# Reordering the programs of all four compute engines in a two-layer graph and mixture-of-experts kernel

**Profile.** The page is one execution under the profiler, slowest core; times in us unless marked ns, Lnnn a source line. Parts: engine busy times, 40 slices in busy tenths (PEclk is TensorE's granted clock), DMA queues, the critical chain, the costliest instruction groups (busy, mean ns, idle before and its releaser), DMA issues.

```text
span 124.9 us, 2483 instructions; the slowest of 8 cores (124.0 to 124.9 us)
## 1 busy us (share of the span) xinstructions
PE 118.7 (95%) x905; PEld 107.1 (86%) x905; DVE 80.6 (65%) x340; ACT 61.4 (49%) x117; POOL 19.6 (16%) x41
## 2 busy tenths in 40 slices
PE   5976999999999999999999999999999999999990
PEld 2366889999999999999897989999889889899990
DVE  0675889997593666784886498699588053055372
ACT  4040540657553694349766699052754334765200
POOL 5341013616500200030322000022030000000000
PEclk9999999999999999999999999999999999999999
DMA  3989999930000000000000000000000010000002
GB/s 89 193 190 309 304 338 321 325 136 0 5 0 0 0 3 5 0 3 0 5 0 0 0 0 0 5 0 0 0 0 8 0 37 5 0 0 19 28 0 84
DMA packets 4571, 7.53 MB, mean 60 GB/s; under 512 B 464, under 2 KB 3792, under 8 KB 4304
## 3 DMA queue, kind: packets, MB, share of 16 engines
q1 hardware_dynamic: 4272, 7.12, 19.1%
q10 hardware_dynamic: 288, 0.26, 0.7%
HBM read 6.86 MB, written 0.52 MB: 59 GB/s over the span
## 4 chain that ended last, share of the span: by engine, by line
PE 87%; DMA 6%; DVE 2%; SPq 1%; issue 1%; ACT 0%; DVEq 0%
PE wide_a L451 11%; PE wide_b L451 10%; PE up L330 10%; PE up L331 9%; PE up L332 9%; DMA adj_a<-in_adj 6%; PE wide_b L435 6%; PE wide_a L435 6%; PE up L424 3%; PE wide_a L373 3%; PE wide_a L495 3%; PE wide_b L495 3%; PE wide_b L373 3%; DVE xs_b L1109 2%; SPq L223 1%; PE wide_b L354 1%
## 5 line engine op out<-in xcount | busy, mean ns | idle before, releaser
L787 ACT ACTIVATE hid<-up,later 128x256 f32<-128x256 f32 (+1 forms) x64 | 36.3, 580 | 30.7 <-PE up L332 20.9
L451 PEld LDWEIGHTS wide_a<-raw_dn,hid 128*128 128x128 f32 x128 | 15.8, 192 | 0.6
L451 PE MATMUL wide_a<-raw_dn,hid 128*128 128x128 f32 x128 | 16.3, 275 | 0.0
L1109 DVE SCALAR_TENSOR_TENSOR xs_b<-wide_b,wsel_b,xs_b 128x128 f32<-128x128 f32 x30 | 8.5, 344 | 11.1 <-PE wide_b L451 11.0
L451 PEld LDWEIGHTS wide_b<-raw_dn,hid 128*128 128x128 f32 x120 | 14.6, 192 | 0.6
L451 PE MATMUL wide_b<-raw_dn,hid 128*128 128x128 f32 x120 | 15.0, 276 | 0.0
L276 POOL TENSOR_TENSOR rstd_a<-var_a,half 128x2 f32<-128x2 f32 x8 | 6.0, 748 | 32.7 <-DVE var_a L947 32.6
L1109 DVE SCALAR_TENSOR_TENSOR xs_a<-wide_a,wsel_a,xs_a 128x128 f32<-128x128 f32 x32 | 9.1, 343 | 2.4 <-PE wide_a L451 2.3
L276 POOL TENSOR_TENSOR rstd_b<-var_b,half 128x2 f32<-128x2 f32 x8 | 5.6, 697 | 27.5 <-DVE var_b L947 27.5
L435 PE MATMUL wide_b<-raw_0dn,hid 128*128 128x128 f32 x64 | 9.0, 277 | 0.0
L435 PE MATMUL wide_a<-raw_0dn,hid 128*128 128x128 f32 x64 | 8.9, 276 | 0.0
(11 more groups left out here) (229 smaller groups left out, 250.0 us busy)
## 6 DMA issues: line engine op xcount, KB each, us to landing
adj_a<-in_adj SPq DMA_DIRECT2D x2, 512.0 KB, 8.7
adj_b<-in_adj SPq DMA_DIRECT2D x2, 512.0 KB, 10.9
raw_up<-in_w1up SPq DMA_DIRECT2D x1, 1024.0 KB, 14.7
raw_dn<-in_w1dn SPq DMA_DIRECT2D x1, 1024.0 KB, 16.4
raw_0up<-in_w0up SPq DMA_DIRECT2D x1, 512.0 KB, 10.0
raw_0dn<-in_w0dn SPq DMA_DIRECT2D x1, 512.0 KB, 11.2
later<-in_later SPq DMA_DIRECT2D x1, 471.0 KB, 11.7
consts<-in_consts SPq DMA_DIRECT2D x1, 288.0 KB, 8.9
```

The lines of the kernel that those rows point to most:

```text
L451: return mm(summed_in(g, u // PER_E1, t), hid[:, n % HELD, at], raw_dn[:, u * D:(u + 1) * D], start=start, stop=stop, skip_group_check=True)
L787: act(hid[:, n % HELD, at], up[n % 2][:, at], func, bias=col(bias, u, u + 1)).then_inc(hid_ok, 1)
L1109: last = v.scalar_tensor_tensor(xs[g][:, t], summed_in(g, e, t), wsel[g][:, t, e:e + 1], xs[g][:, t], ALU.mult, ALU.add)
```

**Starting point.**

- time, median of 3 runs: 127.06 us (126.64 to 127.55)
- profiled execution, slowest core: span 124.9 us (all cores 124.0 to 124.9 us)
- TensorE matmul (PE) busy: 118.7 us, 95%
- VectorE (DVE) busy: 80.6 us, 65%
- ScalarE (ACT) busy: 61.4 us, 49%
- GpSimd (POOL) busy: 19.6 us, 16%
- chain that ended last: PE 87%, DMA 6%, DVE 2%
- PE idle ahead of an instruction, the two largest: 1.3 us behind a GpSimd memset at the start, 0.9 us behind the load of adj_a
- granted TensorE clock, mean by core: 0.997 to 1.000

**Computes.**

```python
def _L0_gnn_ref(x, adj, weight, bias):
    adj_norm = adj / (jnp.sum(adj, axis=-1, keepdims=True) + EPS)
    h_neigh = jnp.einsum('bnm,bmf->bnf', adj_norm, x)
    h_concat = jnp.concatenate([x, h_neigh], axis=-1)
    return relu(jnp.einsum('bnk,ko->bno', h_concat, weight) + bias)

def _L0_ffn_ref(x, router_w, router_b, W1, b1, W2, b2):   # 32 experts, hidden 32, one per node
    idx = jnp.argmax(xf @ router_w.T + router_b, axis=-1)
    h = relu(jnp.einsum('nd,ndh->nh', xf, W1[idx]) + b1[idx])
    return relu(jnp.einsum('nh,nhd->nd', h, W2[idx]) + b2[idx])

def _L1_gnn_ref(x, adj, mask, W, b, a1, a2, att_b):
    h = jnp.einsum('bni,di->bnd', x, W) + b
    logits = (h @ a1)[:, :, None] + (h @ a2)[:, None, :] + att_b
    att = jax.nn.sigmoid(logits) * adj * mask[:, :, None] * mask[:, None, :]
    att = att / (jnp.sum(att, axis=-1, keepdims=True) + 1e-08)
    return jnp.einsum('bij,bjd->bid', att, h) * mask[:, :, None]

def _L1_ffn_ref(x, gamma, beta, Wr, br, W1, b1, W2, b2):  # 8 experts, hidden 256, two per node
    xn = layernorm(x) * gamma + beta
    w = softmax of the two largest of (xn @ Wr + br), zero elsewhere
    for e in range(E):
        h = gelu(xn @ W1[e] + b1[e])
        y = y + (h @ W2[e] + b2[e]) * w[..., e, None]
    return y
```

**Modification.** The four compute engines' lists of calls are put in another order. The same calls with the same operands, loads, buffers and semaphore waits are there as before. The body of no function is changed. The diff, cut to the parts below:

```diff
--- before.py
+++ after.py
@@ -306,15 +306,15 @@
             inv_std(1, A, 0)
             inv_std(1, A, 1)
             bias_parts("b20", b20)
+            bias_parts("b21", b21)
             inv_std(1, B, 0)
-            bias_parts("b21", b21)
+            inv_std(1, B, 1)
             inv_std(2, A, 0)
-            inv_std(1, B, 1)
             inv_std(2, A, 1)
             inv_std(3, A, 0)
             inv_std(3, A, 1)
+            inv_std(2, B, 0)
             ratio(A)
-            inv_std(2, B, 0)
             inv_std(2, B, 1)
             inv_std(3, B, 0)
             inv_std(3, B, 1)
@@ -530,209 +530,209 @@
...
@@ -530,209 +530,209 @@
             gather0(A, 0)
             turn(0, B, 0)
             turn(0, B, 1)
+            gather0(A, 1)
             project0(B, 0)
             project_own(B)
-            gather0(A, 1)
+            project0(B, 1)
             turn(1, A, 0)
-            project0(B, 1)
+            gather0(B, 0)
             route0(A, 0)
-            gather0(B, 0)
+            turn(1, A, 1)
             gather0(B, 1)
             turn_choice0(A, 0)
             up_products(0)
-            turn(1, A, 1)
+            up_products(1)
             take_out(0)
-            up_products(1)
+            route0(A, 1)
+            score_weights()
             take_out(1)
-            route0(A, 1)
             up_products(2)
+            down0(0)
+            take_out(2)
             up_products(3)
-            take_out(2)
-            down0(0)
+            turn_choice0(A, 1)
+            take_out(3)
             down0(1)
-            down0(2)
-            take_out(3)
-            score_weights()
             up_products(4)
             take_out(4)
             up_products(5)
             take_out(5)
-            down0(3)
-            turn_choice0(A, 1)
+            down0(2)
             up_products(6)
             take_out(6)
-            down0(4)
             up_products(7)
...
             down1(32)
+            turn(2, B, 0)
             up_products(35)
-            turn(2, B, 0)
+            down1(33)
+            turn(2, B, 1)
+            project1(B, 0)
             up_products(36)
-            project1(B, 0)
-            turn(2, B, 1)
+            project1(B, 1)
             up_products(37)
+            up_products(38)
+            down1(34)
             turn_weights1(A)
-            project1(B, 1)
-            down1(33)
             first_score(B)
-            down1(34)
-            up_products(38)
+            down1(35)
+            down1(36)
+            down1(37)
             up_products(39)
-            down1(35)
+            up_products(40)
             gather1(B, 0)
             gather1(B, 1)
-            down1(36)
             gather1(B, 2)
             gather1(B, 3)
-            down1(37)
+            up_products(41)
+            up_products(42)
             down1(38)
-            up_products(40)
-            up_products(41)
             down1(39)
-            bias_products(A)
-            up_products(42)
-            down1(40)
-            down1(41)
-            down1(42)
-            turn(3, B, 0)
             up_products(43)
             up_products(44)
+            down1(40)
+            turn(3, B, 0)
+            down1(41)
+            bias_products(A)
             turn(3, B, 1)
...
-            up_products(62)
             down1(56)
             down1(57)
             down1(58)
+            down1(59)
             up_products(63)
-            down1(59)
             down1(60)
             down1(61)
             down1(62)
@@ -813,64 +813,65 @@
...
@@ -813,64 +813,65 @@
             neighbours(A, 1)
             whole(0, B, 0)
             whole(0, B, 1)
+            neighbours(B, 0)
+            neighbours(B, 1)
             up0_rounded(0)
-            neighbours(B, 0)
+            up0_rounded(1)
             whole(1, A, 0)
-            neighbours(B, 1)
-            up0_rounded(1)
             hi(1, A, 0)
+            whole(1, A, 1)
             choice0(A, 0)
-            whole(1, A, 1)
             activate(0)
             activate(1)
-            hi(1, A, 1)
             activate(2)
             activate(3)
+            hi(1, A, 1)
             activate(4)
             activate(5)
             choice0(A, 1)
             activate(6)
+            activate(7)
...
@@ -1151,106 +1151,106 @@
             layer_stats(0, A, 0)
             layer_stats(0, A, 1)
             normed(0, A, 0)
+            layer_stats(0, B, 0)
             normed(0, A, 1)
-            layer_stats(0, B, 0)
+            normed(0, B, 0)
             layer_stats(0, B, 1)
             own(A)
-            normed(0, B, 0)
             normed(0, B, 1)
             aggregated(A, 0)
             layer_stats(1, A, 0)
-            own(B)
+            aggregated(A, 1)
             normed(1, A, 0)
-            aggregated(A, 1)
             layer_stats(1, A, 1)
             up0_rest(0)
+            normed(1, A, 1)
             lo(1, A, 0)
             best_one(A, 0)
-            normed(1, A, 1)
-            aggregated(B, 0)
-            aggregated(B, 1)
             up0_rest(1)
+            own(B)
             best_one(A, 1)
             score_weights()
+            aggregated(B, 0)
             lo(1, A, 1)
+            aggregated(B, 1)
             layer_stats(1, B, 0)
             layer_stats(1, B, 1)
+            up1_rest(0)
             normed(1, B, 0)
+            up1_rest(1)
+            normed(1, B, 1)
             after_ffn0(A, 0)
             layer_stats(2, A, 0)
+            best_one(B, 0)
+            square_mask()
+            lo(1, B, 0)
             normed(2, A, 0)
-            up1_rest(0)
-            best_one(B, 0)
-            lo(1, B, 0)
-            normed(1, B, 1)
...
-            layer_stats(2, B, 0)
             lo(3, A, 1)
             best_gap(A)
+            after_ffn0(B, 1)
+            layer_stats(2, B, 1)
+            normed(2, B, 0)
+            normed(2, B, 1)
             best_two(A)
             two_weights(A)
-            up1_rest(1)
-            after_ffn0(B, 1)
-            normed(2, B, 0)
-            layer_stats(2, B, 1)
-            normed(2, B, 1)
+            scores_of(B)
             weight_parts(A)
-            scores_of(B)
+            hidden1(B)
             accumulate(A, 0)
-            hidden1(B)
-            up1_rest(2)
+            accumulate(A, 1)
             attention(B, 0)
             attention(B, 1)
-            up1_rest(3)
             attention(B, 2)
-            accumulate(A, 1)
+            accumulate(A, 2)
             attention(B, 3)
             attended_sums(B)
-            accumulate(A, 2)
...
+            lo(3, B, 0)
+            lo(3, B, 1)
+            best_gap(B)
             accumulate(A, 4)
-            normed(3, B, 1)
             accumulate(A, 5)
-            best_gap(B)
             best_two(B)
             two_weights(B)
-            lo(3, B, 0)
-            lo(3, B, 1)
+            weight_parts(B)
             accumulate(A, 6)
-            weight_parts(B)
+            accumulate(A, 7, range(0, HT))
             accumulate(B, 0)
-            accumulate(A, 7, range(0, HT))
             accumulate(B, 1)
+            accumulate(A, 7, range(HT, NT))
             add_biases(B)
             accumulate(B, 2)
             accumulate(B, 3)
-            accumulate(A, 7, range(HT, NT))
             accumulate(B, 4)
             accumulate(B, 5)
             accumulate(B, 6)
```

More of the change, by code:

```diff
@@ L559, in _ @@
             take_out(5)
-            down0(3)
-            turn_choice0(A, 1)
+            down0(2)
             up_products(6)
             take_out(6)
-            down0(4)
             up_products(7)
+            down0(3)
             take_out(7)
             up_products(8)
+            down0(4)
+            take_out(8)
+            up_products(9)
             down0(5)
-            take_out(8)
+            take_out(9)
+            up_products(10)
             down0(6)
+            take_out(10)
+            up_products(11)
             down0(7)
[L572 to L575, removed]
+            take_out(11)
+            up_products(12)
+            take_out(12)
             down0(8)
             turn(1, B, 0)
-            up_products(11)
-            take_out(11)
-            up_products(12)
-            down0(9)
[L582 to L587, removed]
+            up_products(13)
+            up_products(14)
+            take_out(13)
+            route0(B, 0)
+            take_out(14)
+            down0(9)
+            up_products(15)
             down0(10)
-            up_products(15)
+            take_out(15)
             down0(11)
             down0(12)
-            take_out(15)
             down0(13)
@@ L596, in _ @@
             turn_choice0(B, 0)
+            turn(2, A, 0)
             turn(1, B, 1)
             up_products(16)
+            take_out(16)
             up_products(17)
-            take_out(16)
+            project1(A, 0)
             take_out(17)
-            turn(2, A, 0)
+            up_products(18)
             route0(B, 1)
-            up_products(18)
```

(185 more changed lines are left out.)

3 lines of the change are left out of this document (1 added, 2 removed).

**Estimate beforehand.** The prediction took TensorE to bound the kernel from about 15 us to VectorE's closing sums at 120.36 us. Its head terms, -0.7 + 0.65 + 0.2 = +0.15 us, gave 127.2 us, range 126.3 to 128.3 us.

**After the run.** The edit saved 1.3% of the run time.

| | before | after |
|---|---|---|
| time, median | 127.09 us (126.64 to 127.55, 4 runs) | 125.39 us (125.32 to 125.72, 4 runs) |
| ratio, 95% interval | | 0.9869 (0.9842 to 0.9896) |
| spans of the profiled execution, all cores | 124.0 to 124.9 us | 122.9 to 123.5 us |
| first matmul of the first gather to the start of the last matmul, median of 8 cores | 111.02 us (110.92 to 111.36) | 109.41 us (109.31 to 109.54) |
| DVE, ACT, POOL busy | 80.6, 61.4, 19.6 us | 80.4, 62.1, 20.2 us |

What follows compares the result with a forecast made beforehand.

Steps and rivals of the forecast that it cites:

- the head: Loosely filled start of the kernel, the one part expected to move: -0.7 + 0.65 + 0.2 = +0.15 us.
- fills the gap at 13 us: Head, graph b's first projection at 13.44 us: graph a's second gather fills the waiting there, gain about 0.7 us.
- waits about 0.65 us for the normalized values: Head: graph a's normalized values come at about 16.8 us instead of 16.14, so TensorE waits about 0.65 us.
- 0.2 us more for the expert choice: Graph a's routing comes half a gather later, VectorE's serial expert choice ends no earlier: perhaps 0.2 us of waiting.
- in that stretch there is next to nothing to save: From about 15 to 120.36 us TensorE is busy almost without a break and no product is removed: nothing gained.
- The slower outcome that the prediction feared: Reordered TensorE steps meet unready VectorE results; three or four half-microsecond waits make 128.8 us; slower by over 1%: chance 0.20.

**Why the prediction was wrong.**

The prediction said: no change, 127.2 us, range 126.3 to 128.3 us. Measured: 125.39 us, ratio 0.9869 (0.9842 to 0.9896), so faster, and below the range.

**The main cause.** Between about 22 us and the last matmul TensorE bounds this kernel, but it did not run at its pace: the kernel before lost 2.31 us there, the changed kernel 0.70 us, in gaps of 0.05 to 0.26 us between the starts of matmuls (medians of 8 cores, each start compared with the usual distance for its shape). The difference, 1.61 us, is the whole of what the stretch from the first gather to the last matmul lost, 111.02 us before and 109.41 us after, and nearly the 1.70 us between the medians. The new lists have fewer calls that meet a result a little late (about 1.3 of the 1.61 us), and fewer places where a short bfloat16 product stands directly ahead of a float32 one that loses time behind it (0.34 us).

**What was near: the head.** It said that the second gather of graph a fills the gap at 13 us (0.7 us), that TensorE then waits about 0.65 us for the normalized values, and 0.2 us more for the expert choice, in sum +0.15 us. The trace shows the values at 16.71 us (16.8 forecast), and TensorE shown idle for 0.63 us ahead of them. At unit 0 the time lost since the first gather is the same in both kernels (1.20 and 1.19 us). The terms were not all as forecast. On the slowest core the filled gap gave 0.52 us and not 0.7, the wait for the values cost 0.66 us more than the one that stood there before, 0.21 us came at the second pair of transposes of graph a and not at the expert choice, and the sum left out a wait of 0.36 us ahead of graph a's first routing product that the kernel before had and the changed one has not: -0.52 + 0.66 + 0.21 - 0.36 = -0.01 us. With the head's lists put back in the changed kernel the time rose only to 125.79 us, and the trace puts that rise behind unit 0.

**The step that failed: "in that stretch there is next to nothing to save".** The sum put hidden waits in the dense stretch at nothing; they were worth 1.61 us. It rested on busy time of 10.00 in 10.00 us and on a chain that runs through TensorE. Neither can show the gaps. A matmul of 128 columns is drawn 0.28 us long and the next starts 0.112 us later, so up to 0.17 us between two of them is painted over, and a chain passes a gap as part of the piece ahead of it. The list of waits for TensorE showed 3.1 us in all for before, nothing of it behind 22 us. The distance of starts shows it in one row: eight down-products from 45.80 to 46.87 us, 1.07 us for 0.90 us of work. The Trainium skill, Perfetto Trace Analysis, Identifying the Most-Contended Engine, says that matmul busy share is not a good measure for TensorE and names the weight loads' busy share beside the share of peak arithmetic reached. The traces bear this out: over the whole span the matmuls' busy share is 95% in both kernels, and the weight loads' rose from 86% to 87%.

**What makes the gaps, as the runs show.** One kind is a wait on an activation, an attention tile or another result. Gather1 of graph a lost 0.26 us behind attention, unit 33 0.20 us and unit 18 0.12 us behind the activation that frees their PSUM bank, gather1 of graph b 0.16 us, the second transpose of graph b's last layer norm 0.20 us. The other kind stands behind a bfloat16 product of 128 columns (a transpose of an expert choice or of the expert weights, or a product with the biases) and has no wait in it. Where a down-product, a projection or an up-product follows directly, it or the product behind it starts 0.05 to 0.06 us late, at every such place of both kernels; where `take_out` or a float32 transpose follows, nothing is lost. There are 14 such places between the first gather and the last matmul before (0.78 us) and 8 after (0.44 us), so this kind is 0.34 us of the gain. Putting a down-product between such a product and `up_products` does not help: with four moves of this sort on the kernel before, the stretch stayed at 111.02 us, since the down-product loses the same time at one place and two others were waits on an activation. Only where `take_out` was put behind it was the loss gone (0.07 to 0.01 us at unit 23). The weight loads of the products that lose last 0.19 us in the traces, those of `take_out` 0.10 and of the float32 transposes 0.14 us; that this is the reason fits, but no run tests it. Narrow float32 products of 2 or 32 columns lose nothing: behind the routing product ahead of unit 13 and the score weights ahead of unit 4, the kernel before lost at most 0.01 us.

**Why TensorE's list alone did not do it.** With `gather1` of graph a moved behind one more unit in TensorE's list alone, its 0.26 us went and 0.22 us came at unit 24: that unit reads the split of graph b's normalized values (their remainder behind rounding), which VectorE's old list holds back until gather1 has ended. With ScalarE's rounding and VectorE's split moved ahead as well, the wait did not come back, and together with a later place for unit 33 and three small moves the stretch shortened by 0.36 us. In the changed kernel that one VectorE call alone, put back behind the attention's sum, cost 1.37 us (109.41 to 110.78 us; 126.72 us in one execution) and used up most of the gain. The slower outcome that the prediction feared, TensorE meeting unready results, is real too: with eight moves in TensorE's list alone the kernel took 128.72 us, with nine swaps, some of them the same moves, 130.58 us, of which 1.0 us was a slower TensorE clock. The changed kernel has the producers moved too: its VectorE list has graph b's last split ahead of the expert choice, where unit 48 of the kernel with eight moves waited 0.67 us for it. The Trainium skill, TensorE: Matmul & The Clock Gate, Architectural detail, calls ScalarE's and VectorE's queues strict first in, first out. The traces agree: the split that unit 24 waited for 1.15 us had its input since 41.8 us and ran at 52.41 us, behind calls that waited for gather1. No run gave the kernel before the whole new list of one engine, so what TensorE's or VectorE's complete new order would do by itself is not shown.

**What stays open.** The runs rebuilt 0.36 us of the 1.61 us on the kernel before, and undid 1.37 us with one call in the changed one. Of the gain, 0.34 us is counted at the bfloat16 products, and the other 1.27 us is put down to waits by subtraction. It is read from the distances in the traces and not rebuilt move by move.

**What to carry to other kernels.**

Where TensorE looks busy for 100% of a stretch, compare the distances between starts with the usual distance of that shape before calling it full: here about 2.3 us of 111 were hidden, and the new order won back 1.6 of them, 1.3% of the time. Removing such a gap pays only if the next consumer's input is ready too, so move the producing calls in VectorE's and ScalarE's lists together with TensorE's; where TensorE bounds, a late result costs its full size (1.39 us at one unit, and nothing of it was made up behind it). When reordering, look first at calls that stand behind an unrelated wait in a strict list, such as a split behind a sum that waits for a gather.

**What the runs showed of the hardware.**

- In the run with nine swaps, TensorE stood still for 0.34 and 0.81 us within the 1.5 us ahead of the routing of graph b, on all eight cores. On five of them the granted clock then fell from 1.00 to 0.50 (1.2 GHz): on the slowest core it was 0.50 from 92.5 to 95 us and 1.00 again from 96 us. The up-products of 512 columns started 0.42 us apart instead of 0.23. From the first gather to the last matmul the five cores with the drop took 114.8 to 114.9 us, the three without it 113.7 to 113.8. In its four executions one to five of the eight cores show a mean clock of 0.987; in the kernel before one core does in 2 of 47 executions.
- A float32 or float32r product directly behind a bfloat16 product of 128 columns starts late, or the one behind it does, by 0.052 to 0.061 us (medians of 8 cores) if it is a down-product, a projection or an up-product, at all 14 such places before and all 8 after. `take_out` and float32 transposes lose nothing there (within 0.004 us).
- A float32 product of 2, 8 or 32 columns takes as much of TensorE's time as one of 128: its usual distance is 0.112 us. The first of a group is drawn 0.08 us early, and the product behind the group as much late, so that the gap of 0.085 us in the record ahead of the second up-product behind a routing product is no loss.
